# Zero columns beside the LSTM's recurrent products, and two unread wide products at the end of each slot

**Profile.** How to read it: one execution, slowest core, us unless ns; L and a number is a source line. 1 busy time by engine, 2 the same in 40 slices (tenths; PEclk the granted TensorE clock), 3 DMA queues, 4 the chain that set the end, 5 groups by cost and what they waited for, 6 DMA issues and landing times. The chain is left out here.

```text
span 783.7 us, 15252 instructions
## 1 busy us (share of the span) xinstructions
PE 637.6 (81%) x5408; PEld 498.4 (64%) x5408; DVE 588.9 (75%) x1534; ACT 455.5 (58%) x1120; POOL 437.0 (56%) x369
## 2 busy tenths in 40 slices
PE   6998388877887977877777887989989999898664
PEld 4333155565554755546666776979888888797553
DVE  3422599989999899987998987445767667676756
ACT  2524678988799987996887771353333333333211
POOL 0660499998899989999898963000303213030322
PEclk9999689979999999999899987555555555555555
DMA  9001143323233223331222310000000000000000
GB/s 372 37 0 47 50 118 108 108 68 94 95 107 98 72 82 108 112 96 55 82 95 81 108 68 1 2 3 2 2 3 5 5 3 5 2 6 1 5 5 8
DMA packets 21995, 45.39 MB, mean 58 GB/s; under 512 B 2464, under 2 KB 3616, under 8 KB 21536
## 3 DMA queue, kind: packets, MB, share of 16 engines
q1 hardware_dynamic: 21920, 44.42, 17.4%
HBM read 43.36 MB, written 1.05 MB: 57 GB/s over the span
## 5 line engine op out<-in xcount | busy, mean ns | idle before, releaser
L1144 PE MATMUL PS<-cf,hC 128*128 128x128 f32 x1024 | 150.4, 294 | 20.7 <-POOL hC L1297 13.0
L1144 PEld LDWEIGHTS PS<-cf,hC 128*128 128x128 f32 x1024 | 127.1, 153 | 52.0 <-POOL hC L1297 23.7
L1297 POOL TENSOR_TENSOR hC<-p,Crow 128x1024 f32<-128x1024 f32 x46 | 108.7, 2363 | 23.8 <-DVE p L1338 23.8
L1338 DVE TENSOR_TENSOR_SCAN p<-PS,mid 128x1024 f32<-128x1024 f32 x45 | 102.8, 2286 | 17.1 <-ACT PS L1221 12.4
L1083 PEld LDWEIGHTS PS<-hp,Wh 128*128 128x128 bf16 x2540 | 85.9, 106 | 43.1 <-DVE hp L1790 39.0
L1083 PE MATMUL PS<-hp,Wh 128*128 128x8 f16 x2540 | 93.2, 170 | 24.2 <-DVE hp L1790 21.7
L1267 POOL TENSOR_TENSOR mid<-dtu,Brow 128x1024 f32<-128x1024 f32 x45 | 106.2, 2362 | 11.4 <-DVE dtu L560 11.0
L1754 ACT ACTIVATE gt<-PS 128x32 f32<-128x32 f32 x128 | 25.2, 197 | 131.8 <-PE PS L1083 122.8
L1221 ACT ACTIVATE PS<-dt,Aneg 128x512 f32<-128x512 f32 x134 | 86.7, 680 | 20.2 <-DVE p L1338 12.1
L1338 DVE TENSOR_TENSOR_SCAN p<-mid,PS 128x1024 f32<-128x1024 f32 x41 | 93.1, 2272 | 0.8 <-ACT mid L1221 0.4
L1236 ACT ACTIVATE p<-dtuT,p 128x256 f32<-128x256 f32 x184 | 79.4, 497 | 0.0
(11 more groups left out here) (326 smaller groups left out, 1323.7 us busy)
## 6 DMA issues: line engine op xcount, KB each, us to landing
Crow<-rows_bc SPq DMA_DIRECT2D x68, 256.0 KB, 3.2
Brow<-rows_bc SPq DMA_DIRECT2D x67, 256.0 KB, 3.4
p<-pack SPq DMA_DIRECT2D x1, 4133.0 KB, 16.0
cb<-conb SPq DMA_DIRECT2D x1, 1184.0 KB, 18.4
p<-pack SPq DMA_DIRECT2D x1, 1024.0 KB, 6.8
p<-pack SPq DMA_DIRECT2D x1, 528.5 KB, 3.8
rows_bc<-dtr SPq DMA_DIRECT2D x4, 128.0 KB, 3.2
y<-res SPq DMA_DIRECT2D x8, 64.0 KB, 1.6
```

What stands on the lines that cost most here:

```text
L1144: mm = eng.matmul(PS[:, YB[q], at:at + 128], hC[g % RING][:, h, (2 * q + b) * 128:(2 * q + b + 1) * 128], ident, start=(n == 0 and at == 0 ...
L1297: eng.tensor_tensor(hC[g % RING], hst[g % RING], Crow[:, j % CROWS, :].unsqueeze(1).to_broadcast([128, 2, HALF]), ALU.mult)\
L1338: eng.tensor_tensor_scan(flat(hst[g % RING]), a, b, 0.0, ALU.mult, ALU.add).then_inc(s_h, 1)
```

**Starting point.**

| what | value |
|---|---|
| median of 3 runs | 783.05 us (782.55 to 783.14) |
| profiled execution: its own time, its span | 785.76 us, 783.7 us |
| TensorE busy, share of the span | 637.6 us, 81% |
| VectorE, ScalarE, GpSimd busy | 75%, 58%, 56% |
| mean granted TensorE clock of the span | 0.763 |
| granted clock, 470 to 475 us and 480 to 485 us | 1.00, 0.50 |
| starts of the recurrent products of two neighbouring slots | 687.54, 689.54 us |
| h written (L1790) between these two | 689.22 us, for 0.17 us |

**Computes.**

```python
def step(carry, xw_t):                      # 128 steps; h and c are 8 x 128
    prev_h, prev_c = carry
    a = xw_t + prev_h @ Wh                  # Wh: 128 x 512
    i = sigmoid(a[:, :H]); f = sigmoid(a[:, H:2*H])
    o = sigmoid(a[:, 2*H:3*H]); g = tanh(a[:, 3*H:])
    next_c = f * prev_c + i * g
    next_h = o * tanh(next_c)
    return (next_h, next_c), next_h
x = x + mixer(lstm(x, cond, ...), ...)      # RWKV-like scan, rms norm, output product
x = x + moe_ffn(wavelet_gate(x, ...), ...)  # the tail
```

**Change tried.** The two parts of h become 64 columns wide, with zeros in columns 8 to 63 that are written once at the start. Each recurrent product passes all 64, and so adds zeros to the columns of later gates and steps. The cell's PSUM column moves out of their reach. At the end of each slot two bfloat16 products of 224 (slots 0 to 15) or 448 columns go to PSUM columns that nobody reads; they wait for nothing and nothing waits for them.

```diff
+WIDE = 8
-        hp = sb("hp", [128, 2, 2, B], F16)
+        hp = sb("hp", [128, 2, 2, WIDE * B], F16)
...
+            eng.memset(hp[:, :, :, :], 0.0).then_inc(pads, 1)
...
+        DENSE = 2
-            return PS[:, LB[c % 2], G4 * CHB:G4 * CHB + B]
+            return PS[:, LB[c % 2], (G4 + 1) * CHB:(G4 + 1) * CHB + B]
...
-            def into(g):
-                return gates(c)[:, (s * G4 + g) * B:(s * G4 + g + 1) * B]
+            def into(g, wide=1):
+                at = (s * G4 + g) * B
+                return PS[:, LB[c % 2], at:at + wide * B]
...
-                            mm = eng.matmul(into(g), Wh3[:, i, g * 128:(g + 1) * 128],
+                            mm = eng.matmul(into(g, WIDE), Wh3[:, i, g * 128:(g + 1) * 128],
                                             hp[:, (t - 1) % 2, part, :], start=False, stop=True,
...
+        def keep_clock(eng, c, t):
+            free = PS[:, LB[(c + 1) % 2], 288:512] if t < PT else PS[:, (c + 1) % 2, CHB:512]
+            for i in range(DENSE):
+                eng.matmul(free, w("identb"), pick32[:, 0:free.shape[1]], start=False, stop=True,
+                           skip_group_check=True)
...
                         tail_at(tail_pe, eng, t)
+                        keep_clock(eng, c, t)
...
-                        eng.tensor_tensor(hp[:, t % 2, 0, :], oo[:, :], tc[:, :], ALU.mult).then_inc(l_hi, 1)
+                        eng.tensor_tensor(hp[:, t % 2, 0, 0:B], oo[:, :], tc[:, :], ALU.mult).then_inc(l_hi, 1)
```

More of the change, by code:

```diff
@@ L670, in moe_pool @@
             eng.memset(keep[:, :], 1.0).then_inc(pads, 1)
-            eng.wait_ge(pads, 7)
+            eng.memset(hp[:, :, :, :], 0.0).then_inc(pads, 1)
+            eng.wait_ge(pads, 8)
             eng.memset(keep[:, :].rearrange("p (b t) -> p b t", t=PT)[:, :, 0:1], 0.0).then_inc(pads, 1)
@@ L836, in moe_act @@
             eng.activation(sgd[:, :], w("decay"), ACT.Sigmoid).then_inc(prep_act, 1)
-            eng.wait_ge(pads, 8)
+            eng.wait_ge(pads, 9)
             for j, (th, kind, i) in enumerate(units):
@@ L1794, in _ @@
                         eng.wait_ge(l_h, t + 1)
-                        eng.tensor_tensor(hp[:, t % 2, 1, :], Hs[:, t * B:(t + 1) * B], hp[:, t % 2, 0, :],
+                        eng.tensor_tensor(hp[:, t % 2, 1, 0:B], Hs[:, t * B:(t + 1) * B], hp[:, t % 2, 0, 0:B],
                                           ALU.subtract).then_inc(l_lo, 1)
```

**Effect.** Run time went up by 0.53%.

| kernel | median us (runs) | ratio to the kernel before, 95% interval |
|---|---|---|
| before | 783.24 (8) | |
| changed | 787.27 (8; 785.79 to 794.01) | 1.0053 (1.003 to 1.0075) |

The account below looks back on a forecast made before the run. The prediction took one chain per slot through TensorE, ACT and DVE as the bound, plus PE-bound excess. It summed 0.08 + 0.11 - 0.05 = 0.14 us x 127 = 18 us, less 2 us: 783 - 16 = 767 us, range 750 to 784.

Parts of the forecast that it names:

- shortens every slot by 0.14 us: Net gain forecast per slot of the loop, 0.08 + 0.11 - 0.05 us, over 127 slots.
- the forecast 18 us: Forecast gain over the loop's 127 slots at 0.14 us each, before 2 us are taken off.
- the wide work raises the clock: TensorE in the loop: 64-column and dense products lift the clock from its low level, 0.50, to the high one.
- a train of twenty 64-wide products stays as long as one of 8-wide products: Recurrent products of a slot: 8-wide ones start 29 ns apart, 64 columns need 26 ns at the high clock.
- TensorE's part of the chain gets 0.08 us shorter in every slot: TensorE's share of each slot's chain: a gain of 0.08 us in the forecast's net sum.
- 0.11 us a slot is TensorE-bound excess that goes with the clock: Slots average 2.11 us against 2.00 us for the chain alone; the 0.11 us PE-bound excess mostly goes.
- the slot of 2.00 us that the forecast took for the chain alone: Baseline slot in which only the chain counts, 2.00 us, set against the average of 2.11 us.
- dense products behind a late wait cost 0.05 us on average: One slot in sixteen waits late for ACT, with the dense products behind the wait: 0.05 us lost on average.
- slots at the low clock cost 2 us, at the start: Wide slots before the clock rises take 2 us off the forecast gain of 18 us.
- The forecast's worst case: Clock stays at 0.50, PE bounds a slot of some 2.95 us, kernel ends near 890 us; slower had 0.17.

**Why the prediction was wrong.**

The forecast was 767 us, from a clock that rises and shortens every slot by 0.14 us. The kernel took 787.27 us against 783.24 us. The gain did not come because TensorE's part of the chain hardly got shorter when the clock rose (the shortest slots went from 1.91 to 1.94 us), and because other engines hold most of the longer slots (one of 2.55 us stayed at 2.56 us). The main cause of the slowdown is that the clock fell back to 0.50 in places, and that the added columns made TensorE the bound there: five slots took 13.8 us in the profiled execution, and 9.7 us once two more dense products (the wide, unread ones) in each of slots 0 to 15 and twelve in a pause of TensorE had kept the clock at 1.00. With that the kernel took 781.84 us, 5.4 us less than the changed one and 0.2% less than the one before; so a clock of 1.00 in the whole loop, with the columns that hold it up, is worth some 1 or 2 us here, and not the forecast 18 us.

- **That the wide work raises the clock: right, but not all the time.** It was the author's estimate from the two windows of the earlier trace rows: in the kernel before, 173 of the 217 records from 200 to 240 us (1.00) are 128 columns wide, and 416 of the 483 from 640 to 680 us (0.50) 8 columns. The granted clock was 1.00 from 534 to 755 us, and 0.50 in the kernel before. With the dense products alone, and h 8 columns wide, TensorE was busy for 275.6 of 280 us, the clock stayed at 0.50, and the kernel took 835.92 us.
- **That a train of twenty 64-wide products stays as long as one of 8-wide products: right at 1.00.** Products start 29 ns apart in the median, against 27 ns with 8 columns at 0.50. The forecast's estimate for 64 columns was 26 ns at 1.00 and 52 ns at 0.50, from 0.41 and 0.81 ns a column. The traces have 29 ns at 1.00, and 53 ns in the slots at 0.50.
- **That TensorE's part of the chain gets 0.08 us shorter in every slot: wrong.** No run shows this term of the sum; it was the author's estimate, with no row behind it. (h is the sum of a high and a low float16 part.) In a clean slot, one of the shortest, the wait from the low part's write to its first product is 0.22 us before and 0.23 us after, its eight products take 0.21 and 0.20 us, and from the last product's start to the gates it is 0.20 and 0.23 us. The last wide product costs 0.03 us more, and the clock gives back almost nothing: the shortest slots went from 1.91 to 1.94 us. From the last 8-column product to the gates it is 0.204 us in the kernel before (0.50) and 0.202 us in the first slots with the dense products alone (1.00), a difference of 0.002 us.
- **That 0.11 us a slot is TensorE-bound excess that goes with the clock: wrong, and the largest miss.** This term was to give 14 us. Over slots 22 to 126 the pitches sum to 222.3 us before, 223.2 us after and 222.9 us with the clock held at 1.00 throughout. Slots that TensorE did bound became shorter (one from 2.11 to 1.94 us), but most of the excess belongs to other engines. The slot in which ScalarE loads tables stays at 4.97 and 4.98 us. In each later group of 16 slots one of 2.55 us stays at 2.56 us, and one of 2.31 us becomes 2.40 us. In the slot of 2.56 us VectorE's own step is longer while GpSimd works. VectorE's timeline of the kernel with the clock held up, first an ordinary slot and then this one:

```profile
691.67 0.17 DVE L1804 TENSOR_TENSOR hp<-oo,tc 128x8 f16<-128x8 f32 x1 [0.16 <-ACT tc L1775]
...
693.86 0.46 DVE L1804 TENSOR_TENSOR hp<-oo,tc 128x8 f16<-128x8 f32 x1
694.24 0.15 DVE L1805 TENSOR_TENSOR Hs<-oo,tc 128x8 f32<-128x8 f32 x1
694.50 0.35 DVE L1809 TENSOR_TENSOR hp<-Hs,hp 128x8 f16<-128x8 f32 x1
```

  GpSimd's timeline over the same stretch:

```profile
693.84 0.45 POOL L1719 TENSOR_TENSOR tail_conv<-tail_conv,tail_tap 128x128 f32<-128x128 f32 x1
694.37 0.46 POOL L1720 TENSOR_TENSOR tail_conv<-tail_conv,x 128x128 f32<-128x128 f32 x1
```

  The write of h takes 0.46 instead of 0.17 us and ends with the GpSimd operation (694.32 and 694.29 us). The two overlap; that the one stretches the other is the author's reading, and no run here took them apart. The baseline was off too: the slot of 2.00 us that the forecast took for the chain alone was not the shortest. Its products started 0.32 us after the write of h began (689.54 and 689.22 us), where a clean slot has 0.22 us.
- **That dense products behind a late wait cost 0.05 us on average: too much.** The slot in sixteen that waits for ScalarE's tail_gT went from 2.41 to 2.49 us, 0.005 us on average, since the shorter products ahead of the wait and behind it made up for most of it. The sum lacked another cost, the 0.03 us in each clean slot.
- **That slots at the low clock cost 2 us, at the start: mis-sized and misplaced.** At the start the clock was already at 1.00. The cost came in slots 12, 13 and 18 to 20, 4.1 us against the kernel with the clock held up, and each slot took 2.35 to 3.25 us. The forecast's worst case, a slot of 2.95 us at 0.50, was near the truth for a slot; it held for five slots in this execution instead of all.

What made the clean slots was the step through VectorE. It writes the high part of h, then h, then the low part by a subtraction that starts 0.35 us later, and the last eight products wait for that, as this slot of the changed kernel shows:

```profile
684.75 0.17 DVE L1802 TENSOR_TENSOR hp<-oo,tc 128x8 f16<-128x8 f32 x1 [0.16 <-ACT tc L1773]
...
684.98 0.76 PE L1087 MATMUL PS<-hp,Wh 128*128 128x64 f16 x20 [0.49 <-DVE hp L1802]
...
685.10 0.17 DVE L1807 TENSOR_TENSOR hp<-Hs,hp 128x8 f16<-128x8 f32 x1
...
685.77 0.20 ACT L1766 ACTIVATE gt<-PS 128x32 f32<-128x32 f32 x1 [1.12 <-PE PS L1087]
```

With four of the twelve high-part products left out, the clean slot stayed at 1.94 us.

What stays open: each fall of the clock was met by its own addition, and the two were tried together only. The runs of the changed kernel that have no trace reach 794 us; that more slots at the low clock make these is argued from the trace of one execution. It fits that the mean granted clock was 0.923 in the run of 794.01 us and 0.938 in that of 785.79 us.

**What to carry to other kernels.**

Before paying for a higher TensorE clock, find the waits that end last: here the last eight products of a clean slot waited for VectorE's low part, and the slot took 1.91 us at 0.50 and 1.94 us at 1.00. Work that is added to hold the clock can become the bound where the clock falls (here 0.03 us in a clean slot at 1.00, and slots of 2.35 to 3.25 us around the stretches at 0.50), so ask what each pause of TensorE will do, and fill the pause as well: twelve products in a pause of 2.75 us, with two more in each of slots 0 to 15, brought 5.4 us.

**What was not expected of the hardware.**

With the recurrent products 8 columns wide, the dense products left the clock at 0.50 for 280 us, and TensorE was busy for 275.6 of these. 64-column products without the dense ones let it change back and forth (0.60 in the mean from 540 to 600 us); with both it was 1.00 from 534 to 755 us. After the pause of 2.75 us it stayed at 0.50 for 10 us, though TensorE was busy for 9.2 of these. From the start of a slot's last 8-column product to the activation that waits for it, it took 0.20 us at either level.
